# Attention of a post-norm block: a head in 32 rows of float32r, a unit of one pair and two key tiles

**Profile.** The page is one execution under the profiler, slowest core; times in us unless marked ns, Lnnn a source line. Parts: engine busy times, 40 slices in busy tenths (PEclk is TensorE's granted clock), DMA queues, the critical chain, the costliest instruction groups (busy, mean ns, idle before and its releaser), DMA issues.

```text
span 190.1 us, 3087 instructions; the slowest of 8 cores (188.6 to 190.1 us)
## 1 busy us (share of the span) xinstructions
PE 157.7 (83%) x1097; PEld 77.0 (41%) x1112; DVE 130.0 (68%) x283; ACT 106.8 (56%) x151; POOL 37.7 (20%) x102
## 2 busy tenths in 40 slices
PE   0580840749999999999999999999999899999970
PEld 0250210213332323333323333223339799999950
DVE  3071991697888888988988888860404998475743
ACT  2178000967788677676676666689886284223200
POOL 8832044041343134101110110311000110000101
PEclk9998765587999999999999999999999999999998
DMA  4866999223210000000000000000043000600000
GB/s 41 266 203 145 129 116 165 68 83 83 57 35 1 4 1 0 4 1 1 0 4 1 1 4 1 1 2 6 0 105 121 0 0 5 221 0 3 0 29 28
DMA packets 7663, 9.18 MB, mean 48 GB/s; under 512 B 1408, under 2 KB 5024, under 8 KB 7648
## 3 DMA queue, kind: packets, MB, share of 16 engines
q1 hardware_dynamic: 7520, 8.72, 21.1%
q0 software_dynamic: 128, 0.26, 0.6%
HBM read 6.30 MB, written 0.28 MB: 35 GB/s over the span
## 4 chain that ended last, share of the span: by engine, by line
PE 68%; issue 9%; DVE 8%; DMA 7%; SPq 3%; ACT 2%; POOL 1%; POOLq 0%; DVEq 0%; ACTq 0%
PE psO L458 18%; PE psB L444 15%; PE psA L428 14%; DMA KX<-k_parts 5%; PE psA L591 4%; DVE maxima L791 4%; PE psB L557 3%; SPq L258 3%; DMA xT_sb<-xT 3%; PE psB L559 3%; PE psB L558 3%; PE psA L398 2%; PE psB L428 1%; PE psM L473 1%; PE psM L480 1%
## 5 line engine op out<-in xcount | busy, mean ns | idle before, releaser
L791 DVE TENSOR_REDUCE maxima<-psA 128x1 f32<-128x512 f32 x112 | 75.0, 689 | 12.3 <-PE psA L428 11.7
L661 ACT ACTIVATE probs<-psB 128x1024 f32<-128x1024 f32 x64 | 65.4, 1023 | 23.4 <-PE psB L444 21.9
L428 PE MATMUL psA<-KX,QX 128*128 128x512 bf16 x105 | 41.8, 409 | 7.7 <-DMA KX<-k_parts 5.0
L458 PE MATMUL psO<-probs,VX 128*32 128x256 f32 x512 | 40.7, 391 | 0.6 <-ACT oT_sb L672 0.4
L444 PE MATMUL psB<-QX,KX 128*128 128x512 bf16 x120 | 37.5, 390 | 0.7 <-DVE maxima L791 0.5
L428 PEld LDWEIGHTS psA<-KX,QX 128*128 128x128 bf16 x112 | 11.3, 101 | 38.1 <-DVE maxima L791 16.9
L557 PE MATMUL psB<-x1T_hi,w_hi 128*128 128x256 f32 x64 | 20.4, 319 | 0.7 <-DVE silu_sb L940 0.7
L458 PEld LDWEIGHTS psO<-probs,VX 128*32 128x32 f32 x512 | 10.3, 108 | 26.5 <-issue 21.5
L736 ACT ACTIVATE silu_sb<-psB 128x512 f32<-128x512 f32 x16 | 9.6, 598 | 18.8 <-PE psB L559 13.1
L360 POOL CAST max_parts<-row_max 128x4 bf16<-128x4 f32 x16 | 3.0, 186 | 82.9 <-DVE row_max L798 49.0
L559 PE MATMUL psB<-x1T_hi,w_lo 128*128 128x256 f32 x64 | 17.9, 280 | 0.0
(11 more groups left out here) (103 smaller groups left out, 142.2 us busy)
## 6 DMA issues: line engine op xcount, KB each, us to landing
w_in<-w SPq DMA_DIRECT2D x8, 256.0 KB, 5.0
share_in<-share_scratch SPq DMA_DIRECT2D x2, 768.0 KB, 5.4
KX<-k_parts SPq DMA_DIRECT2D x6, 192.0 KB, 6.3
w_sb<-w SPq DMA_DIRECT2D x8, 128.0 KB, 6.3
Q_rows<-q_parts SPq DMA_DIRECT2D x6, 96.0 KB, 9.0
xT_sb<-xT SPq DMA_DIRECT2D x2, 256.0 KB, 5.7
share_in<-share_scratch SPq DMA_DIRECT2D x2, 256.0 KB, 3.6
KX<-k_parts POOLq DMA_DIRECT2D x4, 64.0 KB, 2.6
```

The costliest lines, as they stand in the source:

```text
L428: nc.tensor.matmul(max_banks[bank], QX[:, pair, g, head, tile * P:(tile + 1) * P], KX[:, pair, half * BANK:(half + 1) * BANK], start=True, ...
L458: last = nc.tensor.matmul(psO[h * VCOLS:(h + 1) * VCOLS, cols], VX[:, tile, quad * QH + h, :], probs[:, n % PBUF, h, :], start=(tile == 0) ...
L661: nc.scalar.activation(probs[:, n % PBUF].rearrange("p h t -> p (h t)"), psB[n % 2][:, :], ACT.Exp, scale=SCALE).then_inc(exp_done, 1)
L791: nc.vector.tensor_reduce(maxima[:, pg % 2, half, head, tile:tile + 1], max_banks[max_bank(2 * m + head)[0]], AX_X, ALU.max).then_inc(max_ ...
```

**Old kernel.**

| what | before |
|---|---|
| median of 3 runs | 208.82 us (191.57, 208.82, 208.85) |
| the profiled execution, its own time | 191.87 us |
| its span, slowest core | 190.1 us |
| PE busy | 157.7 us, 83% of the span |
| DVE / ACT / POOL busy | 130.0 / 106.8 / 37.7 us |
| granted TensorE clock, 10 to 20 us | 0.90 |
| granted clock, 25 to 35 us | 0.50 |
| granted clock, 42 to 60 us | 0.91 |
| HBM read | 6.30 MB |

**Task.**

```python
# x [4, 1024, 128], 16 heads of 8; 8 experts, 2 taken
qkv = einsum('bse,ef->bsf', x, w_qkv)              # q, k, v per head
attn = softmax(einsum('bhsd,bhtd->bhst', q, k) / sqrt(8))
x = layernorm(x + (attn @ v).reshape(b, s, e) @ w_out)
probs = softmax(einsum('bsh,eh->bse', x, router_w))
weights, indices = top_k(probs, 2)                 # then normalised
gate, up = split(einsum('bsh,ehi->bsei', x, w13))  # all experts
y = einsum('bsei,eih->bseh', silu(gate) * up, w2)
x = layernorm(x + (y[taken] * weights).sum())
```

**Modification.** q and k are now float32r in two parts with three products of parts. A head holds 32 rows (`SLOT`): 24 of terms, interleaved with the row of its shift; four heads lie one under another. Every score product takes the 32 rows of its head alone, and the two heads of a pair stand in different quarters of TensorE's rows. A step is two key tiles of one pair: four score products of 256 columns. A unit of maxima is one query tile, half the keys and both heads: two products of 512 columns and one reduction of 1024. Units run 10 ahead of the steps, not 14. Scores and maxima share three buffers of two banks in turn. The third bfloat16 parts, the head masks and the cuts of the maxima are gone; the shift is turned in float32. The products with V of the two key tiles go to different column quarters, and a product with `fold` adds them when the output is turned. TensorE also multiplies zeros: 32 products ahead of the first unit, six a step up to step 1, and three (later two) in every step that doesn't begin a pair.

```diff
-PARTS = 3
-Q_PART = [0, 0, 0, 1, 1, 2]
-K_PART = [0, 1, 2, 0, 1, 0]
-SLOT_GROUPS = [2, 6]
-AHEAD = 14
-EARLY = 24
+PARTS = 2
+Q_PART = [0, 0, 1]
+K_PART = [0, 1, 0]
+STRIDE = TERMS + 1
+SLOT = STRIDE * D
+ROW_GROUPS = [(0, 1), (1, 2), (2, 4)]
+AHEAD = 10
+IDLE_FIRST, IDLE_STEP, IDLE_MORE = 32, 6, 3
+IDLE_UNTIL = 12
+IDLE_ALWAYS = 2
+IDLE_COLS = 256
...
+def slot_of(pair):
+    quad, odd = divmod(pair, 2)
+    return 2 * (quad % 2), 2 * (quad // 2) + odd
+
+def fill_order():
+    fills = []
+    for n in range(-AHEAD, ENTRIES):
+        if n >= 0:
+            fills.append(("scores", n))
+        if n + AHEAD < ENTRIES:
+            fills.append(("maxima", n + AHEAD))
+    return fills
+
+BUFFERS = 3
+def buffer_of(kind, n):
+    return (FILL_OF[kind, n] + BUFFERS - 1) % BUFFERS
+def fill_before(kind, n):
+    i = FILL_OF[kind, n] - BUFFERS
+    return FILLS[i] if i >= 0 else None
...
-        QX = sb("QX", [P, PAIRS, GROUPS, 2, G], BF16)
-        KX = sb("KX", [P, PAIRS, S], BF16)
+        zero_sb = sb("zero_sb", [P, IDLE_COLS], BF16)
+        QX = sb("QX", [P, DEPTH, OWN], F32R)
+        KX = sb("KX", [P, DEPTH, S], F32R)
...
-        psB = [bank(f"psB{i}", 2 * BANK) for i in range(2)]
-        psA = [bank(f"psA{i}") for i in range(2)]
+        wide = [bank(f"wide{i}", 2 * BANK) for i in range(BUFFERS)]
...
+            def idle_products(count, target, adds=False):
+                for _ in range(count):
+                    nc.tensor.matmul(target, zero_sb[:, 0:P], zero_sb[:, 0:G], start=not adds, stop=not adds)
+
+            def buffer_free(kind, n):
+                former = fill_before(kind, n)
+                if former is not None:
+                    pe.wait_ge(exp_done if former[0] == "scores" else max_done, former[1] + 1)
...
+                buffer_free("maxima", m)
+                target = wide[buffer_of("maxima", m)]
+                for head in range(2):
+                    rows = slice((slot + head) * SLOT, (slot + head + 1) * SLOT)
+                    token = g * G + tile * P
+                    last = nc.tensor.matmul(target[:, head * BANK:(head + 1) * BANK], QX[rows, at, token:token + P],
+                                            KX[rows, at, half * BANK:(half + 1) * BANK], start=True, stop=True)
+                last.then_inc(keys_scored, 1)
...
+                buffer_free("scores", n)
+                target = wide[buffer_of("scores", n)]
+                for k in range(KT):
+                    keys = slice((j * KT + k) * P, (j * KT + k + 1) * P)
+                    for head in range(2):
+                        rows = slice((slot + head) * SLOT, (slot + head + 1) * SLOT)
+                        last = nc.tensor.matmul(target[:, head * BANK + k * G:head * BANK + (k + 1) * G], KX[rows, at, keys],
+                                                QX[rows, at, g * G:(g + 1) * G], start=True, stop=True)
                 last.then_inc(scores_ready, 1)
...
-                for h in range(QH):
-                    last = nc.tensor.matmul(psO[h * VCOLS:(h + 1) * VCOLS, cols], VX[:, tile, quad * QH + h, :], probs[:, n % PBUF, h, :],
-                                            start=(tile == 0), stop=(tile == KEY_TILES - 1))
+                if j == 0:
+                    need(pe, out_copied, pg)
+                else:
+                    idle_products(IDLE_MORE if n < IDLE_UNTIL else IDLE_ALWAYS, psO[:, pg % 2 * G:(pg % 2 + 1) * G], adds=True)
+                for i in range(2 * KT):
+                    head, k = divmod(i, KT)
+                    last = nc.tensor.matmul(psO[i * VCOLS:(i + 1) * VCOLS, pg % 2 * G:(pg % 2 + 1) * G], VX[:, j * KT + k, 2 * pair + head, :],
+                                            probs[:, n % PBUF, i, :], start=(j == 0), stop=(j == PER_PAIR - 1))
...
-            pe.wait_ge(part_rest, 3)
+            pe.wait_ge(part_low, 3)
+            idle_products(IDLE_FIRST, psO[:, 0:G])
             for n in range(-AHEAD, ENTRIES + LAG):
                 if 0 <= n < ENTRIES:
                     score(n)
+                if n + AHEAD < ENTRIES:
+                    score_max(n + AHEAD)
+                if n < LAG:
+                    idle_products(IDLE_STEP, psO[:, 0:G])
                 if n >= LAG:
                     times_v(n - LAG)
...
-                nc.vector.tensor_reduce(maxima[:, pg % 2, half, head, tile:tile + 1], max_banks[max_bank(2 * m + head)[0]], AX_X, ALU.max).then_inc(max_done, 1)
+                nc.vector.tensor_reduce(maxima[:, pg % 2, half, :, tile], wide[buffer_of("maxima", m)][:, :].rearrange("p (h k) -> p h k", h=2),
+                                        AX_X, ALU.max).then_inc(max_done, 1)
```

More of the change, by code:

```diff
@@ L73 @@
 MINUS_ONES = -1.0058441162109375
+def slot_of(pair):
+    quad, odd = divmod(pair, 2)
+    return 2 * (quad % 2), 2 * (quad // 2) + odd
 def head_columns():
-    columns, first = [], 0
-    for pairs in SLOT_GROUPS:
+    head_at = {}
+    for pair in range(PAIRS):
+        slot, at = slot_of(pair)
         for head in range(2):
[L81 to L84, removed]
+            head_at[slot + head, at] = 2 * pair + head
+    return [head_at[slot, at] * D + d for half in range(0, DEPTH, 2) for slot in range(SLOTS) for d in range(D) for at in range(half, half + 2)]
 def rows_of_heads():
[L89 to L100, removed]
+    return [[float(row // SLOT), float(row % SLOT)] for row in range(P)]
+def fill_order():
[6 more added lines that the diff above has]
+    return fills
+FILLS = fill_order()
+FILL_OF = {fill: i for i, fill in enumerate(FILLS)}
+BUFFERS = 3
[4 more added lines that the diff above has]
+    return FILLS[i] if i >= 0 else None
 def turn_step(pg):
-    return pg * MPP - 9
+    return (pg + 1) * UNITS - AHEAD + 2
 def pair_turned_at(n):
     return [pg for pg in range(PGS) if turn_step(pg) == n]
[L112 to L117, removed]
 def need(engine, semaphore, count):
@@ L201, in post_ln_block @@
         yT_sb = sb("yT_sb", [P, G])
-        psB = [bank(f"psB{i}", 2 * BANK) for i in range(2)]
-        psA = [bank(f"psA{i}") for i in range(2)]
+        wide = [bank(f"wide{i}", 2 * BANK) for i in range(BUFFERS)]
         psO = bank("psO")
         psM = bank("psM")
+        psB = wide[0:2]
+        psY = [wide[2][:, g * BANK:g * BANK + G] for g in range(GROUPS)]
         y_turned_in = [psM, psO]
-        psM_bf = psM[:, :].bitcast(BF16)
-        max_banks = [psA[i][:, :] for i in range(2)] + [psB[i][:, k * BANK:(k + 1) * BANK] for i in range(2) for k in range(2)]
         wqkv_in, x_in = [sem(f"{name}_weights_in") for name in "qkv"], [sem(f"x_in{i}") for i in range(2)]
@@ L244, in post_ln_block, with lay_rows, lay_q, lay_k @@
         out_ready, out_stored = sem("out_ready"), sem("out_stored")
-        SPLITS = [(k_parts[:, :, 0:BANK], psA[0]), (q_parts[:, :, :], psO), (k_parts[:, :, BANK:S], psA[1])]
-        part_ready = [part_high, part_mid, part_split]
+        SPLITS = [(k_parts[:, :, 0:BANK], wide[0][:, 0:BANK]), (k_parts[:, :, BANK:S], wide[0][:, BANK:2 * BANK]), (q_parts[:, :, :], psO[:, :])]
+        K_SPLITS, ALL_SPLITS = 2, 3
+        part_ready = [part_high, part_low]
+        def lay_rows(engine, i, t, tile, parts, part, splits, laid):
+            first, last = ROW_GROUPS[i]
+            columns, pitch = parts.shape[2], parts.shape[1] * parts.shape[2]
+            rows = tile[t:t + 1, first:first + 1, :].bitcast(F32)
+            source = parts[first // 2 * (P // 2) + first % 2:, part, :].bitcast(F32)
+            every = 2 // (last - first)
+            engine.wait_ge(part_ready[part], splits)
+            engine.dma_start(bass.AP(rows.tensor, rows.offset, [[STRIDE * DEPTH * columns, P // STRIDE], [columns, last - first], [1, columns]]),
+                             bass.AP(source.tensor, source.offset, [[every * pitch, P // 2 // every], [1, columns]])).then_inc(laid[i], 16)
+        def lay_q(engine, i, t):
+            lay_rows(engine, i, t, QX, q_parts, Q_PART[t], ALL_SPLITS, q_rows_in)
+        def lay_k(engine, i, t):
+            lay_rows(engine, i, t, KX, k_parts, K_PART[t], K_SPLITS, k_rows_in)
         Q_TERMS = list(range(TERMS))
         K_TERMS = sorted(range(TERMS), key=lambda t: K_PART[t])
[L253 to L264, removed]
         block = ctx.enter_context(nc.Block())
@@ L284, in _ @@
             sp.wait_ge(kx_cleared, 1)
[L285 to L292, removed]
+            sp.wait_ge(q_cleared, 1)
+            for i in range(len(ROW_GROUPS)):
+                for t in K_TERMS:
+                    lay_k(sp, i, t)
+                if i > 0:
+                    for t in Q_TERMS:
+                        lay_q(sp, i, t)
             sp.dma_start(wout_sb[:, :], w_out).then_inc(weights_in, 16)
@@ L299, in load_shift @@
                 g, pair = divmod(pg, PAIRS)
+                slot, at = slot_of(pair)
                 sp.wait_ge(shift_copied, pg + 1)
-                sp.dma_start(QX[SHIFT_ROW:SHIFT_ROW + PARTS, pair, g].rearrange("a h (t q) -> a (h t) q", q=P),
```

(118 more changed lines are left out.)

189 lines of the change are left out of this document (64 added, 125 removed).

**Effect.** Faster: a run takes 3.4% less time than it did.

The changed kernel took 185.1, 185.6 and 185.8 us, the kernel before 191.6 and 192.4 us: a ratio of 0.966, 95% interval 0.960 to 0.973. (Medians over all runs, 185.71 and 200.59 us, also hold executions, one of the changed kernel among them, in which the cores of a die ran slower; the ratio leaves them out.) The profiled execution took 185.13 us, span 183.1 us. It is 7 us less, not the 15 us forecast.

What follows compares the result with a forecast made beforehand. PE set the pace before; the prediction took VectorE to bound the changed attention. From 191.9 us it took 13 off the attention and 8 off the start, added 6 for friction: 177 us, range 170 to 192 us.

Steps and rivals of the forecast that it cites:

- 6 us set aside for friction: Whole kernel: 6 us put back for waits, such as a maximum's fill that waits for the previous exponential.
- I took 8 us off: Start, before step 0: fewer reductions, two bfloat16 cuts and head masks gone, zeros and shared buffers adding waits; 8 us less.
- The price of the lead: Ahead of step 0: ten wide reductions, 12 us, in place of 28 reductions, 19 us.
- the reduction, 1.225 us against 1.22: VectorE: one reduction of 1024 elements takes 1.22 us, less than two of 512 at 690 ns each.
- VectorE becomes the pacer: Attention: VectorE sets the pace, 1.40 us for 54 steps and 1.2 us for the last ten: 88 us, 13 us less.
- TensorE's 1.2 us a step: Attention, if row tiles overlap: scores 0.24 us, maxima 0.22, products with V 0.57 and zeros 0.18 make 1.2 us a step.
- Scores and maxima, forecast 0.24 + 0.22 us: TensorE, each attention step: 0.24 us of scores and 0.22 us of maxima, if row tiles overlap.
- the rival I named: Attention: row tiles don't overlap, PE needs 1.66 us a step, attention 106 us, total about 195 us; chance of slower 0.09.
- Zeros, forecast 0.18 us: TensorE, each attention step: multiplying zeros costs 0.18 us.
- the 0.57 us of the forecast: TensorE, each attention step: the products with V take 0.57 us.
- the zeros might fail to hold the clock: Added to the rival: if zeros don't hold the granted clock at 1.00, the time is worse than about 195 us.

**Why the prediction was wrong in size.**

The way (faster) and the time (177 us in a range of 170 to 192 us) held the measured 185.6 us, but the forecast gain of 15 us was more than twice the measured 6.4 us, because the steps were priced too low. That the time stayed in the range is partly luck: the attention was 18 us longer than its term, and 6 us set aside for friction and 4 us more won at the start made up for more than half of that.

**The main cause of the measured gain is the start.** The first scores start at 29.8 us rather than 42.0, 12.2 us sooner; I took 8 us off. The price of the lead, ten wide reductions in 12 us, was right (the first starts at 18.3 us), and so was the reduction, 1.225 us against 1.22. Mis-sized was the wait that went: before the change VectorE idled 5.85 us, up to 35.1 us, for masked rows, and the sum held about 1 us for everything but the reductions. Shortening the lead doesn't end this wait: in the kernel before with a lead of 10 it was 5.87 us. The new rows do, which come in for four heads at once and need no masks: with them it was gone at a lead of 14 as well.

The shorter lead is needed all the same. With it put back to 14 units, and all else in the code as changed, the kernel took 192.4 us, a ratio to the kernel before of 1.000; step 0 then started at 36.2 us. Of the 8.0 us by which its span was longer, 6.4 are the start and 1.6 the attention, in which the maxima stood more often in the quarters of the scores. So at a lead of 14 the row tiles, the wide reduction and the zeros together bring nothing; and with them the lead can be short. In the kernel before, a step takes a quad of heads; with its lead cut to 10 the quad's second shift came too late, and it took 223.6 us, or 208.1 us with the shift sent sooner. With steps of one pair the shift is turned four steps ahead of its first score.

**The step that failed: "VectorE becomes the pacer ... 1.40 us for 54 steps and 1.2 us for the last ten, 88 us".** The attention took 105.7 us, 1.65 us a step, 4.5 us more than before where 13 less were forecast. TensorE and the buffers set its pace: over eight steps in its middle VectorE was busy 10.6 of 12.8 us, TensorE all of them, and with four more units of maxima done ahead the attention took 107.3 us, no less. The failed term is TensorE's 1.2 us a step. Measured in those eight steps are 1.60 us:

- *Scores and maxima, forecast 0.24 + 0.22 us: measured 0.61 in the mean.* Where the buffer is free and they stand in different quarters, both fit into 0.44 us, as forecast. But a fill of maxima takes the buffer which the preceding exponential read, and in five steps of eight it waits until that ends; in two of these the maxima come wholly behind the scores, and both take 0.83 us. In a sixth, scores in the same quarters hold the maxima up, for as long as the wait does elsewhere. I had named this wait and priced it within 6 us for everything; by the starts it all comes to 1.3 us in eight steps.
- *A burst that stands alone costs more than its streams.* I took 0.24 us for four score products from a long run of products in the expert stage (0.118 us each), which hides what a short burst shows at its ends. With nothing beside them they take 0.43 us. With both heads in the same 32 rows the burst took 0.67 us, with half the weight columns 0.38 us. It is two streams in line, 0.21 us, and some 0.2 us of load and emptying. The heads overlap, so the rival I named, row tiles that don't, wasn't what happened, though its 106 us for the attention are what was measured, by coincidence.
- *Zeros, forecast 0.18 us: measured 0.33 us a pair, 0.24 in the mean.* Without them in the steps a core that kept its clock had a span of 173.4 us rather than 182.1: 9 us.
- *Not in the sum at all:* the product with `fold`, 1.03 us every eighth step (0.13 us a step), where two transposes took 0.44 us, and the turn of the shift, 0.20 us every fourth (0.05 us a step).

The products with V took the 0.57 us of the forecast. So of the 0.40 us a step that were missing, 0.15 are scores and maxima, 0.06 zeros, 0.13 the product with `fold` and 0.05 the turn.

**The zeros and the clock.** I feared that the zeros might fail to hold the clock. With them it was 1.00 in the whole attention, on all eight cores of the profiled execution. With none in the steps the kernel took 187.3 us: some cores fell to 0.50 after 100 us and lost up to 12 us. With none at all it took 198.6 to 221.1 us. The zeros' worth is that the slowest core keeps its clock.

Left open: the parts of the start (the rows, the lead, the wider reduction, the clock) were read from the traces and not undone one by one, apart from the lead. No run lets the maxima start without the wait for the exponential, so what this wait costs is read from the trace too. And why the clock falls on some cores and not on others with the same work isn't known.

**What to carry to other kernels.**

Price a short burst on a row-tiled TensorE by its longest line of streams plus its ends, here 0.2 us in float32r, and not by the pace of a long run, unless another burst in other quarters can run beside it. Other bursts have ends too: two zero products took 0.33 us. Ask what a smaller unit lets you start sooner, not only what it does to the steady pace: here the steps became longer and the kernel shorter. When buffers rotate among kinds of work, look for the fill that waits for the reader one step back; an engine shown 100% busy can hold a burst that waits there and could have run beside another.

**What the runs showed of the hardware.**

- Without zeros in the steps, cores of one chip with one program held different clocks over the same stretch: 110 to 120 us at 1.00 on core 6 and 0.50 on core 1. The slowest of eight cores decides, and all five executions had one that fell.
- Without any zeros one core stayed at 0.50 from 60 to 100 us with PE shown busy 40.00 of 40 us. Its matmuls had 32 of 128 rows for the scores and 32 of 128 columns for the values. The Trainium skill ("TensorE: Matmul & The Clock Gate", What's actually happening) has the gate follow how busy the engine has been; by this trace the busy time that a profile shows doesn't tell whether the clock will rise. With zeros over the full array, streamed ahead of and between the tiled products, it was 1.00 on all cores from 29 to 135 us of the profiled execution.
- Score products of two heads in different quarters of the rows overlap fully: 0.43 us for four against 0.67 us from one quarter. Scores and maxima in four different quarters also did: 0.44 us for both. The maxima at 80.70 us even started ahead of two score products (80.91 us) that stand before them in the program.
